# Layer 0's last expert in two parts of the tokens, the router's first part ahead of the shared expert's product, and a first filler on a tile of zeros

## What was changed

At the start, GpSimd clears `no_rows` before `kbd`, and TensorE runs 17 fillers on `no_rows` before it waits for the identity; four fillers on the identity go. In layer 0's last expert, the down product of the first four tiles comes ahead of the gate and up product of the second half, and that of the last four tiles comes behind `t1` and `m`; VectorE adds the first four tiles and takes their statistics before the second half's hidden values, and the lower part of these, `m`'s lower part and the last four adds go between the Newton steps. ScalarE's copies of `t1` and `m` go into the last expert. In layer 1's feed-forward, `router(0)` comes ahead of `shared_gate_up(0)`. Four `bridge` calls have fewer fillers: 8 to 5, 10 to 5, 18 to 14 and 20 to 5.

```diff
--- before.py
+++ after.py
@@ -415,8 +415,8 @@
 
         @block.gpsimd
         def _(pool):
+            nc.gpsimd.memset(no_rows[:], 0.0).then_inc(zeros_ready, 1)
             nc.gpsimd.memset(kbd[:], 0.0).then_inc(zeros_ready, 1)
-            nc.gpsimd.memset(no_rows[:], 0.0).then_inc(zeros_ready, 1)
 
             def for_batches(tbl, count):
                 return tbl.unsqueeze(1).to_broadcast([P, count, tbl.shape[1]])
@@ -814,8 +814,10 @@
                     if not first:
                         pe.wait_ge(s.t_ev, 2 * i)
 
+                pe.wait_ge(zeros_ready, 1)
+                for _ in range(17):
+                    nc.tensor.matmul(psum[2][:, 0:P], no_rows[:, 0:P], no_rows[:, 0:P], start=True, stop=True)
                 pe.wait_ge(ident_loaded, 16)
-                bridge(4, 2)
                 pe.wait_ge(s.w[0], 16)
                 query_weights(W[0])
                 transpose_tiles(0, 0, (6, 7))
@@ -851,7 +853,7 @@
                         score_weights(s, W[1 - u], 2, WQR1, WKR1, QH)
                     pe.wait_ge(s.m_ev, i + 1)
                     if first:
-                        bridge(8, 5)
+                        bridge(5, 5)
                         pe.wait_ge(ln[2].lo, ln[2].before + 2)
                     else:
                         pe.wait_ge(s.g_ev, 2 * i)
@@ -902,17 +904,17 @@
                                                 T1[:, a * DC:(a + 1) * DC], start=True, stop=True)
                 last.then_inc(at[1].m, 1)
 
-            def first_query_weights(t):
+            def first_query_weights(part):
 
                 s = at[1]
-                if t == 0:
+                if part == 0:
                     pe.wait_ge(s.w[0], 16)
                     pe.wait_ge(ff[0].hid, 2 * EXPERTS[0] - 1)
                     score_weights(s, W[0], 0, WQR1, WKR1, QH)
-                elif t == 4:
+                elif part == 1:
                     pe.wait_ge(s.wp_ev, 1)
                     t1(W[0], 1)
-                elif t == NT:
+                else:
                     pe.wait_ge(s.t1_ev, 1)
                     m(W[0], 1)
 
@@ -938,12 +940,10 @@
                     gate_up(2 * i, u, 0, 0)
                     gate_up(2 * i + 1, u, 1, 1)
 
-                def down(i, u, first=False, meanwhile=None):
+                def down(i, u, first=False, tiles=range(NT)):
 
                     pe.wait_ge(s.wd, i + 1)
-                    for t in range(NT):
-                        if meanwhile:
-                            meanwhile(t)
+                    for t in tiles:
                         if t % 4 == 0:
 
                             pe.wait_ge(s.h, 1 + t // 2 if first else 2 * i + t // 4 + 1)
@@ -991,9 +991,12 @@
                 pe.wait_ge(s.wg, ne)
                 gate_up(2 * ne - 2, u, 0, 0)
                 down(ne - 2, 1 - u)
+                first_query_weights(0)
+                down(ne - 1, u, tiles=range(NT // 2))
                 gate_up(2 * ne - 1, u, 1, 1)
-                down(ne - 1, u, meanwhile=first_query_weights)
-                first_query_weights(NT)
+                first_query_weights(1)
+                first_query_weights(2)
+                down(ne - 1, u, tiles=range(NT // 2, NT))
 
             def sparse_ffn():
                 s, l = sparse, ln[3]
@@ -1119,8 +1122,8 @@
 
                 pe.wait_ge(s.wlo, 1)
                 pe.wait_ge(l.lo, l.before + 2)
+                router(0)
                 shared_gate_up(0)
-                router(0)
                 transpose_tiles(3, 1, (6, 7))
                 router(1).then_inc(s.routed_pe, 1)
 
@@ -1132,9 +1135,9 @@
                 positions()
                 pe.wait_ge(l.lo, l.before + 4)
                 shared_gate_up(1)
-                bridge(10, 6)
+                bridge(5, 6)
                 slot_tokens()
-                bridge(18, 6)
+                bridge(14, 6)
                 pe.wait_ge(s.routed_dve, EXPERTS_OF)
                 of = {i: experts_of(i) for i in range(2)}
                 pe.wait_ge(s.wlo, E1 + 1)
@@ -1165,7 +1168,7 @@
             attention0()
             pe.wait_ge(const_loaded, 16 * 5)
             experts(0)
-            bridge(20, 2)
+            bridge(5, 2)
             transpose_tiles(2, 0, (0, 1))
             attention1()
             sparse_ffn()
@@ -1381,12 +1384,15 @@
                     gates(2 * i, 0)
                     if last:
                         hidden_upper(2 * i, u, 0, 0)
+                        score_weights(at[1], 0, 0, QH)
                     gates(2 * i + 1, 1)
-                    if not last:
+                    if last:
+                        t1_and_m(0, 0, 1)
+                    else:
                         hidden_upper(2 * i, u, 0, 0)
-                    elif n == 0:
-                        score_weights(at[1], 0, 0, QH)
                     hidden_upper(2 * i + 1, u, 1, 1)
+                    if last:
+                        t1_and_m(0, 1, 1)
                     if gu:
                         act.wait_ge(s.gu, 4 * i + 4)
                         gate_up_upper(n, i + 2, u, count)
@@ -1503,8 +1509,6 @@
 
             attention0()
             experts(0)
-            t1_and_m(0, 0, 1)
-            t1_and_m(0, 1, 1)
             normalise(2, 0)
             transposed_tiles(2, 0, (0, 1))
             attention1()
@@ -1817,14 +1821,20 @@
                     hidden(ne - 2)
                     add(ne - 3)
                 hidden_values(2 * ne - 2, 0)
-                for t in range(6):
-                    expert_add(n, ne - 2, t)
+                add(ne - 2)
+                for t in range(NT // 2 + 1):
+                    if t < NT // 2:
+                        expert_add(n, ne - 1, t)
+                    if t > 0:
+                        all_added(t - 1)
+                        statistics(2, t - 1)
                 hidden_values(2 * ne - 1, 1)
-                for t in range(6, NT):
-                    expert_add(n, ne - 2, t)
-                dve.wait_ge(s.h, 2 * ne - 1)
-                dve.wait_ge(s.hhi, 2 * ne)
-                u = (ne - 1) % 2
+
+            def last_hidden_lower():
+
+                s, u = ff[0], (EXPERTS[0] - 1) % 2
+                dve.wait_ge(s.h, 2 * EXPERTS[0] - 1)
+                dve.wait_ge(s.hhi, 2 * EXPERTS[0])
                 V.tensor_tensor(hT[u][1][:, HALF:2 * HALF], hid[:, 1, :], hT[u][0][:, HALF:2 * HALF].bitcast(F32),
                                 ALU.subtract).then_inc(s.h, 1)
 
@@ -1997,6 +2007,9 @@
                 elif k == 8:
                     out_weights_lower(at[0], 0, 5)
 
+            def all_added(t):
+                dve.wait_ge(ff[0].x, NT * (EXPERTS[0] - 1) + t + 1)
+
             normalise(0, 0, arrived)
             normalise(0, 1, arrived, meanwhile=first_lower_parts)
             attention0()
@@ -2007,27 +2020,20 @@
 
             def second_group(k):
 
-                if k < 4:
-                    expert_add(0, EXPERTS[0] - 1, 4 + k)
+                if k == 2:
+                    last_hidden_lower()
+                elif k == 5:
+                    m_lower(0, 1)
+                elif 8 <= k:
+                    expert_add(0, EXPERTS[0] - 1, k - 4)
+
+            def first_group_lower(k):
+                if k == 1:
+                    lower_part(2, 0, (0, 1), [0])
                 elif k == 4:
-                    m_lower(0, 1)
-
-            def all_added(t):
-                dve.wait_ge(ff[0].x, NT * (EXPERTS[0] - 1) + t + 1)
-
-            def first_group_lower(k):
-                if k == 5:
-                    lower_part(2, 0, (0, 1), [0])
-                elif k == 9:
                     lower_part(2, 0, (0, 1), [1])
 
 
-            for t in range(5):
-                if t < 4:
-                    expert_add(0, EXPERTS[0] - 1, t)
-                if t > 0:
-                    all_added(t - 1)
-                    statistics(2, t - 1)
             normalise(2, 0, meanwhile=second_group)
             normalise(2, 1, all_added, meanwhile=first_group_lower)
             lower_part(2, 1, (6, 7))
```

## The program it belongs to

```python
x = x + jnp.tanh(g_xattn[0]) * _L0_xattn_ref(_layernorm(x, axis=-1), ctx_512, ...)
x = x + jnp.tanh(g_ffn[0]) * _L0_ffn_ref(_layernorm(x, axis=-1), ...)
x = x + jnp.tanh(g_xattn[1]) * _L1_xattn_ref(_layernorm(x, axis=-1), ctx_512, ...)
x = x + jnp.tanh(g_ffn[1]) * _L1_ffn_ref(_layernorm(x, axis=-1), ...)

# attention, both layers (16 heads of 128, context of 64 values)
q_hk = (hidden_q @ Wq.T).reshape(b, s, H, K)
q_big = jnp.einsum('bshk,hkq->bshq', q_hk, w_kc_q)      # layer 0 also turns q_big
q_r = jnp.einsum('bshq,hqr->bhsr', q_big, W_qr)
k_r = jnp.einsum('bld,hdr->bhlr', kv_rope, W_kr)
attn = jax.nn.softmax(jnp.einsum('bhsr,bhlr->bhsl', q_r, k_r), axis=-1)
ctx_c = jnp.einsum('bhsl,bld->bhsd', attn, kv_rope)
out = jnp.einsum('bhsd,hkd->bshk', ctx_c, w_kc_kv).reshape(b, s, H * K) @ Wo.T

# feed-forward, layer 0: 8 experts, top 2; layer 1: 16 experts, top 2, and a shared one
probs = jax.nn.softmax(xt @ Wr.T + bias, axis=-1)
topk_val, topk_idx = jax.lax.top_k(probs, 2)            # weights normed to sum 1
y = jnp.einsum('tei,eih->teh', jax.nn.silu(g) * u, Wd)  # g = xt @ Wg, u = xt @ Wu
routed = jnp.einsum('tke,tk,teh->th', oh, w, y)
shared = jax.nn.silu(xt @ sWg) * (xt @ sWu) @ sWd       # layer 1 alone
```

## The kernel as it stood

| what | value |
|---|---|
| median of 3 runs | 490.54 us |
| the profiled execution's own time | 490.92 us |
| its span in the profile | 489.1 us |
| TensorE matmul busy | 449.6 us (92%) |
| VectorE busy | 335.3 us (69%) |
| ScalarE busy | 192.2 us (39%) |
| GpSimd busy | 205.4 us (42%) |
| chain that ended last | TensorE 65%, VectorE 10%, issue 10%, GpSimd 8%, DMA 4% |
| granted clock, 400 to 405 us | 0.72 |
| granted clock, 275 to 295 us | 1.00 |

### One profiled run, no edit

How to read it: one execution, slowest core, us unless ns; L and a number is a source line. 1 busy time by engine, 2 the same in 40 slices (tenths; PEclk the granted TensorE clock), 3 DMA queues, 4 the chain that set the end, 5 groups by cost and what they waited for, 6 DMA issues and landing times.

```text
span 489.1 us, 9620 instructions
## 1 busy us (share of the span) xinstructions
PE 449.6 (92%) x3452; PEld 364.0 (74%) x3452; DVE 335.3 (69%) x773; ACT 192.2 (39%) x379; POOL 205.4 (42%) x179
## 2 busy tenths in 40 slices
PE   4989999999999999998999989999989999799940
PEld 4856766765765679987989978888749998799830
DVE  5858767767766675779777956556576778666643
ACT  2341241241251540332433246666467432366620
POOL 1596235235237110264563003534218622776274
PEclk9999999999999999999999999999999989999975
DMA  8420220220420800001210135241232230467764
GB/s 272 135 78 1 79 78 0 78 78 0 142 85 18 292 1 2 0 1 34 65 32 1 64 157 166 84 137 57 93 134 66 96 111 12 111 166 166 132 205 138
DMA packets 22224, 43.63 MB, mean 89 GB/s; under 512 B 3408, under 2 KB 12752, under 8 KB 22192
## 3 DMA queue, kind: packets, MB, share of 16 engines
q1 hardware_dynamic: 19936, 37.03, 22.9%
q0 software_dynamic: 2256, 6.16, 6.0%
HBM read 35.06 MB, written 8.13 MB: 88 GB/s over the span
## 4 chain that ended last, share of the span: by engine, by line
PE 65%; DVE 10%; issue 10%; POOL 8%; DMA 4%; ACT 1%; POOLq 1%; SPq 0%; DVEq 0%
PE ps L613 13%; PE ps L615 12%; PE ps L614 12%; PE ps L760 6%; PE ps L671 4%; PE ps L738 3%; POOL fg L595 3%; DMA xg<-xn_rows,idx 2%; PE ps L683 2%; POOL probs L480 2%; PE ps L693 2%; DVE PT_lo L1578 2%; POOL experts_split L503 1%; PE ps L704 1%; PE ps L634 1%
## 5 line engine op out<-in xcount | busy, mean ns | idle before, releaser
L471 POOL TENSOR_TENSOR qc<-qc,qs 128x512 f32<-128x512 f32 x32 | 40.3, 1281 | 70.0 <-DVE qs L1636 70.0
L613 PE MATMUL ps<-xs_hi,A_hi 128*128 128x512 f32 x128 | 52.7, 412 | 1.7 <-DVE xs_lo L1569 1.5
L480 POOL TENSOR_TENSOR probs<-probs,rowrec 128x512 f32<-128x512 f32 x28 | 28.6, 1042 | 60.6 <-DVE rowrec L1609 60.5
L615 PE MATMUL ps<-xs_hi,A_lo 128*128 128x512 f32 x128 | 50.1, 391 | 0.0
L614 PE MATMUL ps<-xs_lo,A_hi 128*128 128x512 f32 x128 | 50.0, 391 | 0.0
L1597 DVE TENSOR_REDUCE rowmax<-ps 128x8 f32<-128x512 f32 x32 | 22.0, 686 | 28.3 <-PE ps L671 28.3
L584 POOL DMA_INDIRECT xg<-xn_rows,idx x31 | 30.0, 968 | 25.3 <-DVE idx L1901 12.7
L1578 DVE TENSOR_TENSOR N_lo<-ps,N_hi 128x512 fp32r<-128x512 f32 (+2 forms) x32 | 17.5, 548 | 30.3 <-ACT N_hi L1177 30.2
L503 POOL TENSOR_TENSOR experts_split<-experts_raw,experts_split 128x768 fp32r<-128x768 f32 (+1 forms) x16 | 29.1, 1837 | 19.4 <-ACT experts_split L1177 19.4
L613 PE MATMUL ps<-N_hi,PT_hi 128*128 128x256 f32 x128 | 36.5, 285 | 0.0
L615 PE MATMUL ps<-N_hi,PT_lo 128*128 128x256 f32 x128 | 36.2, 283 | 0.0
(11 more groups left out here) (225 smaller groups left out, 1239.5 us busy)
## 6 DMA issues: line engine op xcount, KB each, us to landing
W<-attn SPq DMA_DIRECT2D x8, 672.0 KB, 4.2
W<-attn SPq DMA_DIRECT2D x16, 320.0 KB, 4.0
W<-attn SPq DMA_DIRECT2D x8, 608.0 KB, 3.9
y_rows<-yout SPq DMA_DIRECT2D x15, 256.0 KB, 3.3
WF<-ffn SPq DMA_DIRECT2D x8, 384.0 KB, 4.1
experts_raw<-ffn SPq DMA_DIRECT2D x2, 1536.0 KB, 6.9
experts_raw<-ffn SPq DMA_DIRECT2D x2, 1152.0 KB, 5.5
y_rows<-no_rows SPq DMA_DIRECT2D x1, 1920.0 KB, 11.0
```

The source lines that it names most:

```text
L471: nc.gpsimd.tensor_tensor(qc[:, j, tk], qc[:, j, tk], qs[:, 1 - j, tk], ALU.add).then_inc(at[0].turned, 1)
L480: nc.gpsimd.tensor_tensor(part, part, rowrec[:, 4 * h:4 * h + 4, :].unsqueeze(3).to_broadcast([P, 4, 2, L]), ALU.mult).then_inc(s.p, 1)
L613: nc.tensor.matmul(dst, lhs[0], rhs[0], start=start, stop=False)
L615: return nc.tensor.matmul(dst, lhs[1], rhs[0], start=False, stop=stop)
```

## Timing with the edit

The edit saved 0.61% of the run time.

The kernel after takes 487.06 us (median of 6 runs, 485.7 to 488.51) beside 490.45 us before: ratio 0.9939, interval 0.9919 to 0.9959. Measured once more on another occasion (12 runs) it took 487.71 us beside 489.59 us, ratio 0.9967, interval 0.9946 to 0.9988. The kernel is faster by 0.3 to 0.6%, 3.4 us in the first comparison and 1.9 us in the second. A single kernel's runs spread over 2.5 to 6.3 us, more than any one part of the change is worth.

The account below looks back on a forecast made before the run. TensorE was taken to bound the kernel (busy 449.6 of 489.1 us), with only waits to save at the three places. Gains of 1.3, 1.2 and 1.0 us sum to 3.5 us, less some loss: 487.1 us, range 485.6 to 489.4 us.

Parts of the forecast that it names:

- The start: Kernel start: seventeen fillers on zeros speed TensorE up before W lands; W's products take about 1.4 us, 1.3 us gained.
- The handover: Last expert to next layer norm: transposes start at 278.85 us instead of 280.04 us, 1.2 us gained.
- the 1.2 us of the sum: Last expert: VectorE's chain to its normalised tiles counted out at 278.4 us, the transposes at 278.85 us; 1.2 us gained.
- The routing: Router: half the fillers let the one-hot product end near 410.8 instead of 411.9 us, 1.0 us gained.
- the exchange of the router's first part and the shared product: Router: moving its first part itself gives at most 0.2 us.
- The gathers hand the lead on: Behind the router: the gathers follow the one-hot product's 1.0 us gain; no separate size given.
- The way to the other side: Fewer fillers and four last-expert gaps drop the clock, or zeros fail to speed up: 492 us; slower by over 0.2%: 0.05.

## Review

### Why the prediction was right

The prediction was 487.1 us, and 487.06 us was measured first and 487.71 us the second time. That the first agrees to 0.04 us is luck: the gain forecast was 3.4 us, and the two comparisons gave 3.4 and 1.9 us. The mechanism was right: the kernel is faster because TensorE waited less and ran fewer slow products or needless fillers at the three places that the prediction named. In the profiled executions the 4.2 us of shorter span came from the start with what precedes the last expert (1.7 us), the handover from the last expert to layer 1's attention (2.0 us) and the routing (1.2 us), less 0.9 us given back in the routed blocks; the rest, 0.2 us, is the last stretch and rounding. The main cause by these traces is the handover: from the last expert's first product to the second query half of layer 1 it is 25.90 us instead of 27.92 us, and with that part left out of the change 27.88 us again. The start comes second: with its 17 fillers cut to 4, the first queries start 6.45 us behind the first product of W instead of 4.96 us. That each stage grows shorter by its own part is shown. How much of the timed gain each part makes is not: with the last expert's part left out the kernel took 487.62 us, with it 487.71 us.

**The start, forecast 1.3 us.** It was said that the first products run slowly though their data are there, and that fillers on zeros would bring the engine to its faster level before W lands. Right: the eight W products took 1.54 us instead of 2.93 us, and 2.90 us with 4 fillers on zeros. That the engine speeds up after about 4 us of fillers was an assumption that no row of the kernel before shows: the filler records start 0.21 us apart and then 0.11 us apart, and the change came 3.3 to 6.1 us behind the first of them in the five executions with 17 fillers. So they ended at 6.8 to 8.1 us, each time before W's first product. The reading of 0.26 us for a slow record is 2.07 us divided by eight and takes in the length of the last one; by 0.21 us, an estimate, 34 slow records would have ended near 9 us and not at 10 us. From the first W product to the last expert's first product it was 252.8 us before and 251.4 us after, 1.3 us as forecast, but the kernel before was at its slowest there: without the 17 fillers the other executions took 251.6, 252.3 and 252.3 us, with them 251.3 to 251.5 us. That makes 0.9 us on the average. The other 0.4 us of the 1.7 us is W's earlier landing, which no run ties to the change. The prediction let VectorE's chain keep some of it. Indeed 0.6 us is lost between the first queries and the last expert; to which engine was not followed. The Trainium skill ("TensorE: Matmul & The Clock Gate", "What's actually happening") says that the slow clock is the default and that activity releases it; by that rule, the trace agrees. The granted clock in the profile does not show it: it reads 1.00 from the start, and the level there is told only by the products' durations.

**The handover, forecast 1.2 us.** Mis-sized: it was 2.0 us. The transposes of the next layer norm came 1.45 us earlier in this stage (18.82 us behind the last expert's first product before, 17.37 us after), near the 1.2 us of the sum. The sum had ended there, and left out what the change does behind them: VectorE makes the lower parts of the first tiles behind Newton steps 1 and 4 of the second group of the layer norm instead of 5 and 9, as the last hunk of the diff shows. Put back late, they cost the first queries 1.0 us (22.34 us behind the last expert's first product against 21.35 us). That also frees TensorE earlier for the second group's transposes, which used to wait until the queries had ended at 286.54 us.

**The routing, forecast 1.0 us.** Right in the first profile (13.64 to 12.40 us), and only where the clock's fall lands well. In eight of the nine profiled executions the granted clock falls to 0.50 in this stage, at one of two places. In five it fell 1.1 to 2.8 us behind the start of the router's second part, with transposes and products of 16 columns just before and TensorE counted busy for 1.8 to 2.0 us of 2 us. Then fillers and the shared expert's first down products were slow, ahead of a wait for VectorE that is 1.8 us long in the four executions where nothing ahead of it was slow, and it cost next to nothing: the stage took 12.40 and 12.42 us with fewer fillers, as the 12.45 us of the one execution without a fall, and 13.55 and 13.64 us with the old ones, so 1.2 us come from the fillers. With the old fillers and a fall of about 7 us it outlasted that wait, and the stage took 14.77 us. In the other three the fall came 8 us behind the router's second part, right after that wait of 1.8 us and small products. It lay over the shared expert's second gate and up product, which the one-hot product stands behind, and the stage took 13.75 to 13.87 us even with fewer fillers: all of the gain gone. That happened in three of the six executions with the router's part, in one of them with the very same kernel as the fast one. The one execution without a fall had the same wait of 1.8 us, so the wait alone does not decide it. The prediction gave the exchange of the router's first part and the shared product at most 0.2 us; no run has this exchange without the fewer fillers. The late falls came only in kernels that have it (three of six, against none of three without), and whether it moves them is open.

**The gathers hand the lead on: in part.** The prediction let the gathers follow the index list. They were issued as much earlier, but TensorE waited 2.39 us for the tokens of the third group of blocks instead of 1.09 us. In four of the five executions with the last expert's part, these tokens were used 9.7 to 10.5 us behind the cast of the index list, in all the others 9.2 us. The fifth gather was issued 6.17 us behind that cast before as after, but landed 4.2 us after its issue instead of 2.9 us, just when the wait ended. What delays it was not found.

**The way to the other side.** It was said that fewer fillers and four idle gaps around the last expert (1.4 us at most) might let the clock fall, for 492 us. The gaps came smaller than feared, 0.26, 0.37, 0.73 and 0.63 us in the first profile, with 1.19 us ahead of the first queries. The fall is real: it came in three of five executions with the last expert's part (windows at 0.50) and in none of the four without it. The Trainium skill ("TensorE: Matmul & The Clock Gate", "HAM oscillation — how this bites in real kernels") ties such a fall to idle gaps between bursts; here each idle gap ahead of it was at most 0.74 us in the whole change, with TensorE busy for 1.26 us of 2 us. Its price was mis-sized: for the whole kernel 0.9 us of the 2.0 us in the handover (26.80 us against 25.90 us), not 5 us, since the slow stretch lasted some 3.4 us by the windows and lay over twelve passes of the down product and some fillers alone. Over the first queries, in the kernel with the lower parts put back late, a fall cost about 1.2 us (27.89 us against the 26.7 us that had been expected without one).

**Left open.** The parts do not add up by their timed medians. The start's and the router's parts together measured 0.9967, alone 1.0003 and 1.0005; the last expert's part alone 0.9976; the whole 0.9939 and 0.9967. The stages of the traces show where leads are made and lost, but one profiled execution per kernel does not say how often the clock falls badly. The spread of the runs goes with the granted clock: of 60 runs of the kernel before, the 19 with a clock of 0.983 or more had a median of 488.1 us and the 41 others one of 489.95 us, and the times of the two groups do not overlap. No run of the first group was profiled, so where these 1.8 us are lost is not shown. In the traces the last expert's part gives 2.0 us when the clock holds; how much of the timed gain it makes is not settled.

### What to carry to other kernels

Fillers at the very start, on data that need no load, pay if the first real products wait for a load and would run slowly. They should end just before the load lands, with some room, since the same 34 records took 5.6 to 7.0 us here. When a filler is cut or an order changed, look at where the clock's next fall will lie: over fillers with a wait behind them it is nearly free (12.40 us of routing against 12.45 us without a fall), over products that a chain waits for it takes the whole gain (13.87 us). Where runs of a kernel spread wider than a part is worth, compare stages between landmarks of the traces, and time the parts in combination too, since leads of about 1 us did not add here. Look at the granted clock of each timed run beside its time before a difference of 1 or 2 us is read from medians.

### What the hardware showed beyond expectation

- Products of a tile of zeros bring TensorE to its faster level as other work does: behind 34 records on zeros the W products took 1.54 us, behind 8 records 2.90 us.
- The granted clock fell from 1.00 to 0.50 without one long idle time: with TensorE busy 1.26 us of 2 us in pieces, and in the routing of five executions with transposes and products of 16 columns ahead of it while the engine counted as busy. In three others it fell there after an idle time of 1.8 us, and in one it stayed at 1.00 after the same idle time. It stayed at 0.50 for 3.4 us in most of these falls and for about 7 us in one.
- The same kernel's stage can differ by 1.5 us between two executions (12.40 and 13.87 us of routing) with the fall over fillers in one and over a product on the chain in the other.
- The time of a run goes with its mean granted clock too: 487.6 to 488.7 us at 0.983 and more, 489.0 to 491.8 us below, for one kernel in 60 runs.
